# Moving two ScalarE row operations behind the first evictions, and waiting tile by tile in a pre-norm transformer layer

## The diff under test

Three things are altered in the second stage. The row statistics are split: VectorE's four operations stay at the head of the turn, ScalarE's Ln and Exp come behind the third copy of z (in the last turn, which has no copies, they stay ahead of the rest), and the clearing of the statistics bank comes behind the eighth. The first output tile of the projection waits for attnT one tile at a time instead of for all eight. The first output tile of the first feed-forward product does the same with ln2.

```diff
--- before.py
+++ after.py
@@ -415,12 +415,12 @@
                 WG(nc.vector, s_vch, s_vch.n)
                 s_rowv2.inc(nc.vector.scalar_tensor_tensor(
                     var2[:, :], msq2[:, :], EPS_LN, m22[:, :], ALU.add, ALU.subtract))
+
+            def emit_rowpre2_act(bb):
                 WG(nc.scalar, s_rowv2, bb + 1)
                 s_sch.inc(nc.scalar.activation(lnv2[:, :], var2[:, :], AF.Ln))
                 WG(nc.scalar, s_sch, s_sch.n)
                 s_rstd2.inc(nc.scalar.activation(rstd2[:, :], lnv2[:, :], AF.Exp, scale=-0.5))
-                if bb + 1 < NBB:
-                    s_mz2.inc(nc.scalar.memzero(PB[7][32:33, 0:NB]))
 
             def emit_negm2(bb):
                 WG(nc.vector, s_rstd2, bb + 1)
@@ -566,9 +566,14 @@
                             WG(nc.vector, s_mmproj, 8 * b)
                         s_aev.inc(nc.vector.tensor_tensor(
                             attnT[:, p, :], PB[ABANK[p % 3]][:, 0:NB], zbcs[:, p, :], ALU.mult))
+                        if p == 2 and b >= 1:
+                            emit_rowpre2_act(b - 1)
+                    if b >= 1:
+                        s_mz2.inc(nc.scalar.memzero(PB[7][32:33, 0:NB]))
                     if b >= 1:
                         emit_negm2(b - 1)
                 if b == NBB:
+                    emit_rowpre2_act(b - 1)
                     emit_negm2(b - 1)
 
                 def emit_bcast2(bb):
@@ -591,7 +596,6 @@
                 if b < NBB:
                     for j in range(CK):
                         if j == 0:
-                            WG(nc.tensor, s_aev, 8 * b + 8)
                             WG(nc.tensor, s_pev, 8 * (b - 1) + 7)
                             if b == 0:
                                 WG(nc.tensor, s_wp, 16)
@@ -602,6 +606,8 @@
                         else:
                             WG(nc.tensor, s_pev, 8 * b + j - 1)
                         for d in range(CK):
+                            if j == 0:
+                                WG(nc.tensor, s_aev, 8 * b + d + 1)
                             pj_mm = nc.tensor.matmul(PB[6 + j % 2][:, 0:NB],
                                                      wproj_sb[:, d, j * 128:(j + 1) * 128],
                                                      attnT[:, d, :],
@@ -658,7 +664,6 @@
                     bb = b - 1
                     for w in range(WK):
                         if w == 0:
-                            WG(nc.tensor, s_lnx2, 8 * bb + 8)
                             WG(nc.tensor, s_aev, 8 * b + 7 if b < NBB else s_aev.n)
                             if bb == 0:
                                 WG(nc.tensor, s_w1, 16)
@@ -667,6 +672,8 @@
                         else:
                             WG(nc.tensor, s_hev, 32 * bb + w - 1)
                         for c in range(CK):
+                            if w == 0:
+                                WG(nc.tensor, s_lnx2, 8 * bb + c + 1)
                             f1_mm = nc.tensor.matmul(PB[w % 2][:, 0:NB],
                                                      w1_sb[:, c, w * 128:(w + 1) * 128],
                                                      ln2[:, c, :],
```

## The program it belongs to

```python
# x: (8, 4096, 1024) f32; 16 heads of 64; linear attention, then a feed-forward part of width 4096
def attn(x, w_qkv, w_proj, b_proj):
    q, k, v = split(x @ w_qkv.T)              # per head: (d, n)
    q = relu(q); k = relu(k)
    z = 1.0 / (einsum('bhd,bhdn->bhn', k.sum(-1), q) + eps)
    context = einsum('bhdn,bhen->bhde', v, k)
    out = einsum('bhde,bhen->bhdn', context, q) * z[:, :, None, :]
    return out.reshape_to(B, N, C) @ w_proj.T + b_proj

def ffn(x, w1, b1, w2, b2):
    return relu(x @ w1 + b1) @ w2 + b2

x = x + attn(layernorm(x))
x = x + ffn(layernorm(x))
```

## Where the time went without the edit

| | us |
|---|---|
| median of three runs | 1995.79 (1995.09 to 1998.01) |
| profiled execution, its own time | 1992.81 |
| its span, slowest core (all cores 1985.1 to 1991.8) | 1991.8 |
| TensorE matmul busy | 1617.3 (81%) |
| VectorE busy | 575.5 (29%) |
| ScalarE busy | 487.7 (24%) |
| TensorE idle ahead of the first feed-forward product (L670), 16 blocks | 49.5 |
| TensorE idle ahead of the projection (L605), 16 blocks | 15.0 |

### Its profile

How to read it: one execution, slowest core, us unless ns; L and a number is a source line. 1 busy time by engine, 2 the same in 40 slices (tenths; PEclk the granted TensorE clock), 3 DMA queues, 4 the chain that set the end, 5 groups by cost and what they waited for, 6 DMA issues and landing times.

```text
span 1991.8 us, 32227 instructions; the slowest of 8 cores (1985.1 to 1991.8 us)
## 1 busy us (share of the span) xinstructions
PE 1617.3 (81%) x12000; PEld 1126.0 (57%) x12000; DVE 575.5 (29%) x1295; ACT 487.7 (24%) x1033; POOL 94.1 (5%) x218
## 2 busy tenths in 40 slices
PE   0001799999996699989989899899898998989978
PEld 0000244444443376867768678676686776867757
DVE  0001433333321434133241332413324234142220
ACT  0000232333332232241321413223133231231311
POOL 1000000000000000000000000000000000000000
PEclk9999799999998698989989889899898998989989
DMA  9999222111001306246253362442624426245142
GB/s 151 165 124 108 43 43 43 38 40 39 21 27 30 138 31 192 107 117 195 79 172 115 108 216 78 152 131 93 222 86 138 147 82 218 92 132 166 69 168 107
DMA packets 90006, 220.23 MB, mean 111 GB/s; under 512 B 4592, under 2 KB 70128, under 8 KB 72192
## 3 DMA queue, kind: packets, MB, share of 16 engines
q0 software_dynamic: 21072, 100.70, 23.1%
q1 hardware_dynamic: 68784, 117.48, 17.5%
HBM read 226.58 MB, written 33.55 MB: 131 GB/s over the span
## 4 chain that ended last, share of the span: by engine, by line
PE 55%; DVE 8%; issue 3%; ACT 1%; DMA 1%; DVEq 0%; ACTq 0%; SPq 0%
PE PB L670 24%; PE PB L694 23%; PE PB L605 3%; DVE ln L625 3%; DVE tmp L622 3%; PE PB L549 1%; PE PB L533 1%; PE PB L454 1%; PE PB L504 1%; PE PB L551 1%; DMA qb<-qsc 1%; DVE attnT L567 1%; ACT zbcs L561 1%; PE PB L509 0%; DVEq L45 0%
## 5 line engine op out<-in xcount | busy, mean ns | idle before, releaser
L670 PE MATMUL PB<-ln,w_sb 128*128 128x256 bf16 x4096 | 470.2, 278 | 49.5 <-DVE ln L625 49.0
L670 PEld LDWEIGHTS PB<-ln,w_sb 128*128 128x128 bf16 x4096 | 376.3, 99 | 143.6 <-issue 55.0
L694 PE MATMUL PB<-hT,w2t 128*128 128x256 bf16 x4096 | 449.7, 273 | 3.0 <-ACT hT L680 2.1
L694 PEld LDWEIGHTS PB<-hT,w2t 128*128 128x128 bf16 x4096 | 399.6, 98 | 53.0 <-issue 7.0
L680 ACT ACTIVATE hT<-PB,b1c_sb 128x256 bf16<-128x256 f32 x512 | 243.9, 476 | 280.5 <-PE PB L670 280.0
L332 PE MATMUL PAkv<-wqkv_sb,lnx 128*128 128x512 bf16 x1024 | 222.4, 379 | 0.0
L702 DVE SCALAR_TENSOR_TENSOR outb<-PB,b2c_sb,x 128x256 f32<-128x256 f32 x128 | 61.9, 484 | 408.1 <-PE PB L694 408.1
L234 PE MATMUL PAst<-xa,ones 128*1 128x512 bf16 x64 | 18.5, 441 | 191.2 <-DMA xa<-xT 191.2
L332 PEld LDWEIGHTS PAkv<-wqkv_sb,lnx 128*128 128x128 bf16 x1024 | 99.6, 98 | 124.5 <-issue 5.3
L605 PE MATMUL PB<-attnT,wproj_sb 128*128 128x256 bf16 x1024 | 152.5, 321 | 15.0 <-DVE attnT L567 15.0
L605 PEld LDWEIGHTS PB<-attnT,wproj_sb 128*128 128x128 bf16 x1024 | 112.6, 114 | 53.4 <-issue 23.3
(11 more groups left out here) (92 smaller groups left out, 1001.7 us busy)
## 6 DMA issues: line engine op xcount, KB each, us to landing
w2t<-w2bf SPq DMA_DIRECT2D x64, 1024.0 KB, 6.8
w2t<-w2bf POOLq DMA_DIRECT2D x64, 1024.0 KB, 5.3
x<-xT SPq DMA_DIRECT2D x16, 1024.0 KB, 15.9
outT<-outb SPq DMA_DIRECT2D x16, 1024.0 KB, 10.6
w_sb<-w POOLq DMA_DIRECT2D x1, 8192.0 KB, 92.7
w2bf<-w2r POOLq DMA_DIRECT2D x8, 1024.0 KB, 144.6
xa<-xT POOLq DMA_DIRECT2D x8, 1024.0 KB, 10.8
qsc<-qout SPq DMA_DIRECT2D x64, 128.0 KB, 1.8
```

The source lines that it names most:

```text
L670: f1_mm = nc.tensor.matmul(PB[w % 2][:, 0:NB], w1_sb[:, c, w * 128:(w + 1) * 128], ln2[:, c, :], start=(c == 0), stop=(c == CK - 1))
L694: f2_mm = nc.tensor.matmul(PB[2 + d % 2][:, 0:NB], w2t[:, d % 4, w, :], hT[:, w, :], start=(w == 0), stop=(w == WK - 1))
```

## Measured

The edit saved 3.1% of the run time.

The changed kernel takes 1934.26 us (median of 8 runs, 1927.41 to 1937.87) against 1997.24 us of the kernel before in the same comparison: a ratio of 0.969, interval 0.967 to 0.971. The forecast was 1936 us.

What follows compares the result with a forecast made beforehand. TensorE was taken as busy except where a block begins. The waits' terms summed to 3.6 us for each of 15 blocks and 0.75 us for the last, 55 us; with 0.3 us average for clock, 1936 us, range 1912 to 1962.

Steps and rivals of the forecast that it cites:

- VectorE goes from the variance straight to attnT, 1.95 us per turn less: Block head: with Ln, Exp and clearing moved back, zbcs is there earlier and attnT follows the variance directly; 1.95 us less.
- Ln and Exp between the third and fourth copy cost nothing: Between the third and fourth eviction, Ln and Exp finish while VectorE multiplies the first three attnT; nothing charged.
- The projection started tile by tile is worth 0.9 us per turn through the broadcast ahead of ln2, and nothing beyond: Last attnT to first ln2 operation, 4.28 us: about 0.9 us less; no more, since TensorE then idles 3.38 us for ln2.
- the row chain would then end last: Ahead of the first ln2 operation: with j = 0 started tile by tile, the bias-row chain, not the projection matmuls, finishes last.
- The clock of 0.50: The 16 projection matmuls ahead of the broadcast took 3.32 us at granted clock 0.50, 1.2 of 2.4 GHz.
- Seven of eight matmuls ahead of the last ln2 tile are worth 0.75 us: First hidden tile: seven of eight matmuls run before the last ln2 tile, about 0.11 us each, together about 0.75 us.
- Faster steps where the clock no longer halves, 0.3 us on average: Steps between evictions: without the halved clock they might gain 1 us in some blocks; 0.3 us taken on average.
- The way to a slower end: single matmuls keep TensorE at half clock well into the hidden layer: Matmuls a microsecond apart: 9 us more at 1.2 GHz costs 4.5 us per block, ending near 2007 us; slower given 0.04.

## Review

### Why the forecast was right

The main cause is that ScalarE worked through its queue in the order of the program. Ln and Exp, which need the variance, stood ahead of the copies of z, which do not; TensorE and VectorE stood still for both. Moving Ln, Exp and the clearing alone took 47 of the 62 us. The stretch from the last statistics matmul to the first attnT fell from 4.25 to 2.33 us per turn, 29 us in 15 turns. The other 18 us come from two later stretches in which TensorE's time at 1.2 GHz fell: the eight attnT took 0.86 us less per turn (1.03 us at 1.2 GHz instead of 3.75), the hidden layer 0.54 us less (1.31 instead of 2.45), and the stretch between attnT and ln2 0.17 us more. The rest of the gain is the finer wait of the projection, 14 us alone and 12 on top of the others, and that of the hidden layer, 9 us alone and 3, within the noise, on top of the move.

Point by point:

- *VectorE goes from the variance straight to attnT, 1.95 us per turn less.* Right: 1.92 us measured, and the two operations are 0.03 us apart in the trace.
- *Ln and Exp between the third and fourth copy cost nothing.* Right: in a turn of the move alone VectorE paused 0.26 us between the third and the fourth attnT, waiting for that copy, and all eight took 3.77 us. They took the same 3.77 us in a turn at full clock with Ln and Exp left in front (the kernel before with TensorE kept busy), where the pause, 0.30 us, came one tile later.
- *The projection started tile by tile is worth 0.9 us per turn through the broadcast ahead of ln2, and nothing beyond.* Right in size (1.09 us in the whole change, 0.96 us alone) and, alone, in place: no other stretch moved. On top of the others its stretch fell by 1.23 us, and the hidden layer lost 0.49 of it again, at 1.2 GHz for longer. That the row chain would then end last is right too: in the 120 turns the broadcast came 1.23 to 1.64 us after the bias rows before, held by the 16 matmuls, and 0.46 to 0.63 us after them in the whole change. It came 0.47 us after them even where TensorE had stood idle for 1.07 us ahead of it, so the matmuls now hold it by 0.16 us at most. The clock of 0.50 that the forecast gave to the 16 matmuls was read from a window that ends 0.10 us after they begin; over the matmuls themselves (1265.90 to 1269.15) it was 0.55, so the reading is off and what was concluded from it is not.
- *Seven of eight matmuls ahead of the last ln2 tile are worth 0.75 us.* Right in its own stretch: 0.84 us less in the whole change, where the time at 1.2 GHz was as before (2.45 and 2.50 us). On the slowest core TensorE's idle time ahead of that product fell by 13 us, as much as this gives in 16 blocks, but its busy time rose by 14, half of it for matmuls that now stand alone and half by the clock of that core.
- *Faster steps where the clock no longer halves, 0.3 us on average.* Right in kind, and in size by luck: 0.29 us among the eight attnT in the whole change, by a balance that was not foreseen. The move alone took 0.86 us there, since the clock stayed up longer, with TensorE idle for 0.67 us there instead of 2.3: its fall came so late that the eight were done in under 3.9 us in 109 of 120 turns, and in none of the kernel before. With 20 extra matmuls put where TensorE stands idle for 2.3 us ahead of the first attnT, and the order on ScalarE left as it was, the kernel before got 15 us faster and the eight attnT took 3.91 us instead of 4.77, which shows that the idle stretch cost the clock as well as its own length. The 0.54 us that the move alone gave in the hidden layer did not come with the extra matmuls, and what caused it stays open. The finer waits gave some of the clock's gain back: with that of the hidden layer added to the move, the time at 1.2 GHz there rose to 2.73 us.
- *The way to a slower end: single matmuls keep TensorE at half clock well into the hidden layer.* It did not happen: 2.45 us at 1.2 GHz there before, 2.50 after, 1.62 with the finer wait of the hidden layer alone.

The sum forecast 3.9 us per turn and 4.16 were measured. The terms for the waits came out one by one, so the mechanism was right; that the end came within 2 us is luck, since the parts' effects on the clock, up to 0.86 us per turn one way and 0.63 the other, happened to leave what was put in for them. How the gain splits was not foreseen: the sum would have given the move 2.25 us per turn, and alone it gave 3.16.

That the clock among the eight attnT follows from more than the work at the head of the turn is shown by one run: 8 matmuls added behind the feed-forward part of each turn, far from any wait, 13 us of work, made the kernel with the move alone 23 us slower, and the eight attnT were done in under 3.9 us in 25 of 120 turns instead of 109. In the whole change it was 49 of 120. What picks the turns, when a turn begins or how long TensorE was busy ahead of it, was not settled by a run. The Trainium skill, "TensorE: Matmul & The Clock Gate", section "Part 1: The HAM clock gate", says that the chip's watch on TensorE's activity runs free of the program, so that one kernel meets the change of clock at different points; the 49 of 120 turns of one kernel agree with that. It also says that this gate has two levels only and nothing between, and the traces agree: the granted clock in the records of all eight kernels is 0.50 or 1.00, and values between, as in the windows, are means over a stretch with both.

### What to carry to other kernels

An engine that works in program order should not have an operation that waits for a slow chain ahead of evictions that are ready and that free another engine; move it back to the last place where its own reader is still served in time. A wait on the first tile of a product can be split by operand tile: here the stretch that it stands in got shorter each time, alone and on top of the others, but stretches elsewhere got longer with it where the time at 1.2 GHz rose there. Its gain is read from when the product ends, not from the busy and idle columns. Where TensorE's clock falls in some turns and not in others, gains below about half a per cent (10 us here, the 23 less 13 of the added matmuls) may shift between parts of a change, so a part is to be measured alone and on top of the others.

### What was not expected of the hardware

An idle stretch of 2.3 us on TensorE, with sparse matmuls around it, was followed by 3.75 us per turn at 1.2 GHz among the eight attnT behind it; filling it with 20 matmuls left 0.18 us of that and made the kernel 15 us faster although it did more work. And work added where nothing waits cost 23 us instead of its own 13; 6 us of the difference stand among the eight attnT, where the time at 1.2 GHz rose from 1.03 to 2.48 us per turn.
